# Moving eight row maxima of attention into the experts of a fused attention and mixture-of-experts block

**Profiler page.** One profiled execution on the slowest core, in us unless ns is written; L12 is line 12 of the kernel. 1 busy time (PEld: TensorE's weight loads), 2 busy tenths in 40 slices (PEclk: granted clock), 3 DMA queues, 4 the chain that ended last, 5 costly groups with the idle time before them and its releaser, 6 DMA issues.

```text
span 370.3 us, 6693 instructions
## 1 busy us (share of the span) xinstructions
PE 354.5 (96%) x2533; PEld 239.8 (65%) x2533; DVE 274.3 (74%) x370; ACT 250.4 (68%) x328; POOL 202.7 (55%) x283
## 2 busy tenths in 40 slices
PE   7999997899999999999989999999999999999993
PEld 7889787899999999899953333334344343444332
DVE  3996673544638686866578999999999999999314
ACT  1656662755857465574846787887878888788880
POOL 3105746084473326352253467895988859968440
PEclk9999999999999999999999999999999999999999
DMA  7479979976976367652135134071623519020011
GB/s 241 154 267 336 336 243 300 390 257 230 264 218 198 135 216 202 225 159 77 36 81 136 58 89 86 19 159 58 154 78 89 116 39 217 4 60 4 2 59 57
DMA packets 35804, 56.03 MB, mean 151 GB/s; under 512 B 3966, under 2 KB 22732, under 8 KB 35772
## 3 DMA queue, kind: packets, MB, share of 16 engines
q1 hardware_dynamic: 27312, 34.54, 27.7%
q0 software_dynamic: 7232, 19.87, 20.6%
q10 hardware_dynamic: 1228, 1.19, 1.0%
HBM read 37.37 MB, written 17.83 MB: 149 GB/s over the span
## 4 chain that ended last, share of the span: by engine, by line
PE 84%; DVE 5%; DMA 3%; issue 2%; POOL 2%; ACT 2%; SPq 0%; POOLq 0%; ACTq 0%
PE ps L1401 15%; PE ps L1114 14%; PE ps L1116 13%; PE ps L1115 13%; PE ps L1383 11%; PE ps L1269 10%; PE ps L1109 5%; DVE negm L988 2%; PE ps L1104 2%; DMA parts_scratch<-parts 2%; DMA xd_even<-slots_scratch 1%; POOL acc L598 1%; ACT probs L805 1%; POOL xn L595 1%; DVE turned L1036 0%
## 5 line engine op out<-in xcount | busy, mean ns | idle before, releaser
L988 DVE TENSOR_REDUCE negm<-ps 128x2 f32<-128x1024 f32 x128 | 150.0, 1212 | 12.0 <-PE ps L1269 10.6
L805 ACT ACTIVATE probs<-ps 128x1024 f32<-128x1024 f32 x128 | 127.5, 1024 | 30.6 <-PE ps L1383 28.9
L463 POOL TENSOR_TENSOR wo_l<-raw_wo,wo_h 128x1024 fp32r<-128x1024 f32 x16 | 38.7, 2421 | 67.7 <-ACT wo_h L690 67.6
L1401 PE MATMUL ps<-probs,vslot 128*32 128x512 f32 (+1 forms) x640 | 71.4, 519 | 0.2
L1014 DVE TENSOR_TENSOR hidden<-g,hidden 128x640 fp32r<-128x640 f32 x32 | 31.9, 1000 | 47.3 <-ACT hidden L761 47.3
L1383 PE MATMUL ps<-stack 50*128 50x512 f32 x256 | 59.5, 466 | 0.4 <-ACT probs L805 0.2
L1269 PE MATMUL ps<-stack 48*128 48x512 f32 x256 | 56.9, 451 | 1.8 <-DVE negm L988 1.3
L1383 PEld LDWEIGHTS ps<-stack 50*128 50x128 f32 x256 | 23.7, 183 | 44.1 <-DVE negm L988 20.6
L502 POOL DMA_DIRECT2D stack<-parts_scratch x96 | 48.9, 525 | 0.4 <-PE ps L1116 0.4
L1114 PE MATMUL ps<-xdT_h,wi_h 128*128 128x320 f32 x128 | 40.4, 316 | 2.3 <-ACT hidden L761 1.8
L1269 PEld LDWEIGHTS ps<-stack 48*128 48x128 f32 x256 | 23.4, 184 | 27.7 <-ACT probs L805 17.0
(11 more groups left out here) (159 smaller groups left out, 605.1 us busy)
## 6 DMA issues: line engine op xcount, KB each, us to landing
stack<-parts_scratch POOLq DMA_DIRECT2D x96, 128.0 KB, 3.8
raw_wi<-in_L_ffn_wi SPq DMA_DIRECT2D x16, 512.0 KB, 5.2
raw_wo<-in_L_ffn_wo SPq DMA_DIRECT2D x16, 512.0 KB, 4.8
parts_scratch<-parts SPq DMA_DIRECT2D x16, 512.0 KB, 6.0
slots_scratch<-zeros POOLq DMA_DIRECT2D x1, 2560.0 KB, 10.1
acc<-in_L_attn_hidden_states SPq DMA_DIRECT2D x4, 512.0 KB, 5.3
expert_rows_scratch<-y_rows SPq DMA_DIRECT2D x8, 256.0 KB, 2.1
out<-acc SPq DMA_DIRECT2D x3, 512.0 KB, 4.1
```

The source lines that it names most:

```text
L463: pool.tensor_tensor(piece(k, wi_l, wo_l), piece(k, raw_wi, raw_wo), piece(k, wi_h, wo_h).bitcast(F32), ALU.subtract).then_inc(w_lo[k], 1)
L805: act.activation(probs[:, st, HP * pr:HP * pr + HP, :], ps[:, 2 * slot:2 * slot + 2, :], ACT.Exp, scale=SCALE).then_inc(s_exp, 1)
L988: dve.tensor_reduce(negm[:, g % 2, c:HG * TB:8], ps[:, slot:slot + 2, :], AX_X, ALU.max, negate=True).then_inc(s_red, 1)
L1401: last = pe.matmul(ps[32 * j:32 * j + 32, 6, col], vslot[:, u, st, j, :], probs[:, st, HP * pr + side, col], start=(st == 0), stop=(st == ...
```

**Timings so far.**

- time, median of 3 runs: 372.9 us (372.76 to 374.13)
- the profiled execution's own time: 372.09 us
- its span: 370.3 us
- TensorE busy, mean granted clock: 354.5 us (96%), 0.998
- VectorE busy: 274.3 us (74%)
- ScalarE busy: 250.4 us (68%)
- GpSimd busy: 202.7 us (55%)

**Task.**

```python
xn = _layernorm(x)
# attention, H = 16 heads of HD = 16
qkv = xn @ Wqkv_w.T + Wqkv_b
scores = einsum('bthd,bshd->bhts', q, k) / sqrt(HD)
attn = softmax(scores, axis=-1)
ctx = einsum('bhts,bshd->bthd', attn, v).reshape(b, s, d)
attn_out = ctx @ out_w.T + out_b
# experts, E = 8, C = 320 slots each
gate = tokens @ gate_weight.T
probs, top1_idx = softmax(gate), argmax(gate)
dispatch = einsum('tec,th->ech', sec_mask, tokens)
h = gelu(einsum('ech,ehi->eci', dispatch, wi))
ffn_out = einsum('tec,ech->th', combine_weights, einsum('eci,eih->ech', h, wo))
return x + attn_out + ffn_out
```

**Patch.** Experts 2 to 7 each take four maxima (24 instead of 16: groups 0, 1 and 2). Eight groups of attention (0 and the odd ones up to 13) now take seven maxima, the six others eight; the order of the uses of the ring comes from a table built in a loop. The columns of maxima have four buffers instead of two. The queries and keys of the first pair are loaded in expert 1, both sides at once, instead of in experts 1 and 2, and the wait for a pair's load stands at the first maximum that needs it.

```diff
-        negm, at = place("negm", [P, 2, HG * TB], F32, at)
+        negm, at = place("negm", [P, 4, HG * TB], F32, at)
...
-        SCORES_AT = (0, 2, 4, 5, 7, 9, 11, 14)
-        MAXIMA_AT = (1, 3, 6, 8, 10, 12, 13, 15)
...
-        FIRST_MAX = {3: (3, 6), 4: (3, 6), 5: (3, 6), 6: (4,), 7: (4,)}
+        FIRST_MAX = {e: (3, 6) for e in range(2, E)}
+        FIRST_OF = {e: sum(2 * len(FIRST_MAX[i]) for i in FIRST_MAX if i < e) for e in range(E + 1)}
+        FIRSTS = FIRST_OF[E]
...
+        FEWER = tuple(g for g in range(MAXED) if g % 2 or g == 0)
+        FULL_ORDER, FEWER_ORDER = "SXSXSSXSXSXSXXSX", "SXSXSSXSXSXSXSX"
+        ring_uses, score_place, max_place, maxima_of = [], {}, {}, []
+        for g in range(GROUPS):
+            k = 0
+            begun = FIRSTS + len(max_place)
+            order = "S" * 8 if g >= MAXED else FEWER_ORDER if g in FEWER else FULL_ORDER
+            for use in order:
+                if use == "S":
+                    score_place[g, k] = len(ring_uses)
+                    k += 1
+                    ring_uses.append((True, 8 * g + k))
+                else:
+                    max_place[FIRSTS + len(max_place)] = len(ring_uses)
+                    ring_uses.append((False, FIRSTS + len(max_place)))
+            maxima_of.append(range(begun, FIRSTS + len(max_place)))
...
-                if e in (1, 2):
-                    load_stack(0, (e - 1,))
+                if e == 1:
+                    load_stack(0)
...
-            def reduce_max(g, c):
-                dve.wait_ge(s_smax, 8 * g + c + 1)
-                if c == 0 and g > 1:
-                    dve.wait_ge(s_msplit, g - 1)
+            def reduce_max(n):
+                g, c = divmod(n, 8)
+                dve.wait_ge(s_smax, n + 1)
+                if c == 0 and g > 3:
+                    dve.wait_ge(s_msplit, g - 3)
...
+                if n % 16 == 0:
+                    pe.wait_ge(d_stack[n // 16 % 4], 16 * STACK_LOADS * (n // 64 + 1))
...
-            pe.wait_ge(s_red, 16)
+            pe.wait_ge(s_red, FIRSTS)
...
-            def max_scores(g, c):
-                if g >= GROUPS:
+            def max_scores(g, i):
+                if g in FEWER and i == 6 or g >= MAXED:
                     return
-                at = place_of_max(g, c)
-                free_slot(at)
-                row_maxima(g, c, 2 * (at % 3))
+                n = maxima_of[g][6 if g in FEWER and i == 7 else i]
+                free_slot(max_place[n])
+                row_maxima(n, 2 * (max_place[n] % 3))
...
-                if u == 0 and p + 1 < PAIRS:
-                    pe.wait_ge(d_stack[(p + 1) % 4], 16 * STACK_LOADS * ((p + 1) // 4 + 1))
```

More of the change, by code:

```diff
@@ L285, in transformer_block @@
         MAXED = GROUPS - 2
-        SCORES_AT = (0, 2, 4, 5, 7, 9, 11, 14)
-        MAXIMA_AT = (1, 3, 6, 8, 10, 12, 13, 15)
[L290 to L305, removed]
+        FIRST_MAX = {e: (3, 6) for e in range(2, E)}
+        FIRST_OF = {e: sum(2 * len(FIRST_MAX[i]) for i in FIRST_MAX if i < e) for e in range(E + 1)}
+        FIRST_BANKS = (4, 6)
+        FIRSTS = FIRST_OF[E]
+        MAXIMA = 8 * GROUPS
+        FEWER = tuple(g for g in range(MAXED) if g % 2 or g == 0)
+        FULL_ORDER, FEWER_ORDER = "SXSXSSXSXSXSXXSX", "SXSXSSXSXSXSXSX"
+        assert FIRSTS + 8 * MAXED - len(FEWER) == MAXIMA
+        ring_uses, score_place, max_place, maxima_of = [], {}, {}, []
[12 more added lines that the diff above has]
+            maxima_of.append(range(begun, FIRSTS + len(max_place)))
         def row_bank(e):
@@ L323, in head_pair @@
             return stack[lo:lo + rows, g // GPB % 2, int(is_k), first_pair(g) + 2 * pr, :]
-        FIRST_MAX = {3: (3, 6), 4: (3, 6), 5: (3, 6), 6: (4,), 7: (4,)}
-        FIRST_OF = {e: sum(2 * len(FIRST_MAX[i]) for i in FIRST_MAX if i < e) for e in range(E + 1)}
-        FIRST_BANKS = (4, 6)
-        assert FIRST_OF[E] == 16
         def wait_used(eng, k, e):
@@ L530, in split_max @@
                     pool.wait_ge(s_mT, g - 1)
-                maxima = negm[:, u, :].rearrange("p (j t) -> p j t", t=TB)
+                maxima = negm[:, g % 4, :].rearrange("p (j t) -> p j t", t=TB)
                 pool.tensor_copy(mpart[:, u, :, 0, :], maxima).then_inc(s_mhi, 1)
@@ L803, in exponential @@
                 act.wait_ge(s_st, 8 * g + k + 1)
-                slot = place_of_scores(g, k) % 3
+                slot = score_place[g, k] % 3
                 act.activation(probs[:, st, HP * pr:HP * pr + HP, :], ps[:, 2 * slot:2 * slot + 2, :], ACT.Exp,
@@ L979, in _ @@
             dve.tensor_tensor(bias[:], ps[:, 7, 0:D], bias[:], ALU.add).then_inc(s_bias, 1)
-            def reduce_max(g, c):
-                dve.wait_ge(s_smax, 8 * g + c + 1)
-                if c == 0 and g > 1:
-                    dve.wait_ge(s_msplit, g - 1)
-                slot = 2 * (place_of_max(g, c) % 3) if g > 1 else FIRST_BANKS[c % 2]
-                dve.tensor_reduce(negm[:, g % 2, c:HG * TB:8], ps[:, slot:slot + 2, :], AX_X, ALU.max,
+            def reduce_max(n):
[3 more added lines that the diff above has]
+                    dve.wait_ge(s_msplit, g - 3)
+                slot = FIRST_BANKS[n % 2] if n < FIRSTS else 2 * (max_place[n] % 3)
+                dve.tensor_reduce(negm[:, g % 4, c:HG * TB:8], ps[:, slot:slot + 2, :], AX_X, ALU.max,
                                   negate=True).then_inc(s_red, 1)
@@ L1022, in expert @@
                 for n in range(FIRST_OF[e], FIRST_OF[e + 1]):
-                    reduce_max(*divmod(n, 8))
+                    reduce_max(n)
             for e in range(E):
@@ L1061, in _ @@
             for g in range(MAXED):
-                for c in range(8):
-                    reduce_max(g + 2, c)
+                for c, n in enumerate(maxima_of[g]):
+                    reduce_max(n)
                     if g == 0 and c == 0:
@@ L1263, in turn_max, with row_maxima @@
                      ).then_inc(s_mT, 1)
-            def row_maxima(g, c, bank):
+            def row_maxima(n, bank):
+                g, c = divmod(n, 8)
+                if n % 16 == 0:
+                    pe.wait_ge(d_stack[n // 16 % 4], 16 * STACK_LOADS * (n // 64 + 1))
                 pr, t = divmod(c, TB)
@@ L1273, in first_max @@
             def first_max(n, e):
-                if n == 0:
-                    pe.wait_ge(d_stack[0], 16 * STACK_LOADS)
                 if n > 1:
@@ L1285, in first_max @@
                     pe.wait_ge(s_mev, 1)
-                row_maxima(*divmod(n, 8), FIRST_BANKS[n % 2])
+                row_maxima(n, FIRST_BANKS[n % 2])
             def turn_back(e):
@@ L1365, in free_slot @@
                     return
-                by_exp, n = scored(at - 3)
+                by_exp, n = ring_uses[at - 3]
                 pe.wait_ge(s_exp if by_exp else s_red, n)
-            def max_scores(g, c):
-                if g >= GROUPS:
+            def max_scores(g, i):
+                if g in FEWER and i == 6 or g >= MAXED:
                     return
-                at = place_of_max(g, c)
-                free_slot(at)
-                row_maxima(g, c, 2 * (at % 3))
+                n = maxima_of[g][6 if g in FEWER and i == 7 else i]
+                free_slot(max_place[n])
+                row_maxima(n, 2 * (max_place[n] % 3))
             def scores(g, k):
                 st, pr = divmod(k, HP)
-                at = place_of_scores(g, k)
+                at = score_place[g, k]
                 free_slot(at)
@@ L1422, in _ @@
                 scores(g, 0)
-                max_scores(g + 2, 0)
+                max_scores(g, 0)
                 if g > 0:
@@ L1428, in _ @@
                 scores(g, 1)
-                max_scores(g + 2, 1)
+                max_scores(g, 1)
                 scores(g, 2)
@@ L1443, in _ @@
                 scores(g, 3)
-                max_scores(g + 2, 2)
+                max_scores(g, 2)
                 scores(g, 4)
                 weigh(g, 0)
-                max_scores(g + 2, 3)
+                max_scores(g, 3)
                 scores(g, 5)
-                max_scores(g + 2, 4)
+                max_scores(g, 4)
                 weigh(g, 1)
                 scores(g, 6)
-                max_scores(g + 2, 5)
+                max_scores(g, 5)
                 if u == 1 and p >= 1:
@@ L1462, in _ @@
                     project(p - 2, 1)
-                max_scores(g + 2, 6)
+                max_scores(g, 6)
                 scores(g, 7)
-                max_scores(g + 2, 7)
+                max_scores(g, 7)
                 weigh(g, 2)
```

**Effect.** New time over old: 1.0133, so slower.

The changed kernel takes 377.85 us (median of 6 runs, 376.44 to 378.87) beside 372.5 us for the kernel before on the same chip. The ratio is 1.0133 with a 95% interval of 1.0110 to 1.0157: it is slower by about 5 us. The profiled execution took 377.79 us with a span of 376.0 us.

What follows compares the result with a forecast made beforehand. The prediction took TensorE to bound the experts and VectorE attention: -7.2 us in attention, +3.4 us in the experts and +1.0 us at the last expert gave -2.8 us, so 370.0 us, range 366.8 to 373.2 us.

Steps and rivals of the forecast that it cites:

- In attention VectorE is the bound: Attention: VectorE busy 19.27 of 20 us; eight reductions fewer in eight groups save at most 9.7 us, about 7.2 expected.
- the row that the prediction reads: Profile row for 20 us of attention, from which the prediction took VectorE busy 19.27 us against ScalarE's 16.39.
- The rival that the prediction named: Attention: seven-maxima groups stay paced by TensorE's order, ScalarE and the ring; some 3 of 9.7 us return, time near 374.5 us.
- Eight more maxima cost 3.4 us in the experts: Experts 2, 6 and 7: each added maximum costs TensorE 0.43 us, so eight add 3.4 us.
- The earlier load of the first pair costs nothing on this path: Expert 1: loading the first pair's queries and keys earlier should cost nothing on this path.
- The last pair leaves about 1 us uncovered at the entry of attention: Last expert: final pair comes after step 6 of 8; of its reductions' 2.36 us about 1 us stays uncovered.

**Why the prediction was wrong.**

The prediction was 370.0 us (366.8 to 373.2); the kernel took 377.85 us. The main cause: a maximum that is moved costs 0.43 us of TensorE in the experts and gives back about 0.15 us in attention, where 0.9 us were expected. That is a loss of 2.2 us for eight. Most of the rest comes from two collisions that the change set up, in expert 2 and at the entry of attention: with both cleared, the kernel took 374.37 us for 377.85.

- **"In attention VectorE is the bound", so eight reductions fewer give back 7.2 us: wrong, and the largest error, 6.0 us.** Attention's groups 1 to 13 became shorter by 1.17 us in all (139.69 to 138.52 us). VectorE was busy for all but about 0.4 us of a group, but that does not make it the only bound: the row that the prediction reads, with VectorE busy 19.27 of 20 us, has TensorE busy for all 20.00 of them (with short waits counted in), and the prediction did not weigh that. With all 104 reductions of attention cut to half of their columns, VectorE's busy time in a pair of groups fell from 19.77 to 12.46 us and the pair only from 21.37 to 20.97. With TensorE's products of probabilities and values shortened instead, a group with seven maxima went from 10.46 to 10.04 us, and one of the kernel before, with eight, only from 10.76 to 10.61. So TensorE's queue, in one fixed order, with its waits for ScalarE and VectorE to free the three double banks, took nearly as long as VectorE already. A group with one maximum less became shorter by 0.27 us on average, 1.90 us in the seven of them among groups 1 to 13. Of this, 0.70 us were lost again in groups 4, 8 and 12, which still have eight: there TensorE now waits 0.33 or 0.34 us for GpSimd's split of the maxima. The rival that the prediction named, that only some 3 us come back, comes closest to what the runs show, and was still too kind.
- **Eight more maxima cost 3.4 us in the experts: right.** Expert 6 grew by 0.85 us and expert 7 by 0.87 for two more each, and expert 2 by 1.72 us for four once its collision was gone.
- **The earlier load of the first pair costs nothing on this path: wrong by 1.41 us in the profile.** At this place GpSimd now issues twelve loads in 6.12 us instead of six in 3.10 us. Its next split of weights came 2.1 us later, and the VectorE subtraction beside it took 3.65 us for 1.60 (another one, with no split beside it, takes 0.82). The products of the maxima that are new in expert 2 then waited on TensorE for the late VectorE: 0.52 us ahead of the first and 0.54 us ahead of the fourth. With the load in an idle gap of GpSimd expert 2 lasted 17.11 us for 18.51; with the load late but no maxima there, 15.40 us, its old length. It takes both. VectorE's subtraction ends 0.67 to 0.69 us after GpSimd's split in the changed kernel and two variants of it, whichever of the two starts first. The Trainium skill, page "SBUF — State Buffer", section "SBUF: two separate sides", says that a VectorE operation with two inputs in SBUF and a GpSimd operation that reads SBUF exclude each other for a whole instruction, and that whichever starts first goes first. The traces fit the exclusion by these 0.67 to 0.69 us. They do not bear out who goes first, if a record's start is taken for the start: in the changed kernel VectorE's record starts at 98.15 us and GpSimd's at 98.72 us, and GpSimd's ends first.
- **The last pair leaves about 1 us uncovered at the entry of attention: right in kind, too small.** TensorE waited 1.41 us there. From the end of the last expert to the transpose that ends group 0 the profiled execution took only 0.31 us more than before (15.47 for 15.16 us), with one maximum less in it. But the granted clock can fall to 0.50 in this stretch: with the load of queries and keys put into a gap of GpSimd, a profiled execution with the same wait (1.45 us) took 17.01 us for it. With the wait cleared as well, the clock still fell in the profiled execution (16.13 us), but the mean clock over the span was 0.994 or less in three of ten runs instead of in seven of eight. The kernel before has such runs too, five of the 17 beside these. The prediction did not reckon with the clock.

The account closes roughly: with the load in the gap and the last expert's maxima two steps earlier, the kernel takes 374.37 us, 1.7 us above the kernel before, where 3.4 us of price less 1.2 us of return give 2.2 us; the interval of that ratio, 1.0013 to 1.0071, is 0.5 to 2.6 us. With the maxima spread as before, and the new table, buffers, waits and place of the load kept, it takes 372.17 us, ratio 0.9985 (0.9964 to 1.0006): without the move, nothing of the loss is left.

Open is how TensorE's time in a group divides between its own work and its waits for the ring, whether another order of the ring in the groups with seven maxima would give back more, and why the clock falls in some executions and not in others of the same kernel. Open too is whether GpSimd's later split is the cause of the 0.23 us by which groups 4, 8 and 12 became longer: no run took that wait away.

**What to carry to other kernels.**

An engine that is busy 96% of a stretch is not shown to be its bound while another, in strict order, needs nearly as long: ask what the group would take if that engine cost nothing, and price the saving by the next engine's own cost of the step. Work moved into a stage where an engine has no gap is paid there in full, and so must earn its whole price where it leaves. Before moving work to the edge of a stage, look at who must finish there: the last reductions held TensorE 1.41 us, and in one profiled execution with such a wait the granted clock fell to 0.50 in the same stretch, which took 17.01 us instead of 15.47.

**What the runs showed of the hardware.**

Less work on TensorE can make a kernel slower: with the products of probabilities and values shortened, the kernel before took 379.04 us in its one run, beside 374.24. The granted clock stayed at 0.50 for much of the first groups, of which groups 1 and 2 took 14.12 us each at a mean clock of 0.62; without the cut they took 10.73 and 10.90 us. Whether the clock falls differs from execution to execution of one kernel: with the load in the gap, one run of eight had a mean clock of 0.997 and took 374.95 us, the others 0.985 to 0.994 and 377.2 to 379.0 us.

A VectorE subtraction of two operands in SBUF takes 0.82 us by itself and 1.59 to 3.69 us where a GpSimd subtraction of 2.4 us runs beside it; in the kernel before, the changed one and two variants it ends 0.67 to 0.69 us after GpSimd's.
